# Two projection banks, four ring banks and new orders on every engine in a six-layer transformer kernel

### What is the reference?

```python
xn = _layernorm(x)
x = x + attn(xn, ...) + ffn(xn, ...)

def attn(x):                       # B, T, 16 heads of 8, latent of 32
    q = x @ Wq + bq
    k, v = split((x @ Wdown + bdown) @ Wup + bup)
    att = softmax(einsum('bthd,btgd->bthg', rope(q), rope(k)) / sqrt(8))
    return einsum('bthg,btgd->bthd', att, v) @ Wout + bout

def ffn(x):                        # 6 layers, 16 heads of 64, window of 32
    for i in range(6):
        x = attn_layer(shift_tokens(x), Wqkv[i], q_scale[i], k_scale[i], Wo[i]) + x
        x = ffn_layer(shift_tokens(x), g[i], bln[i], W1[i], b1[i], W2[i], b2[i]) + x

def attn_layer(x, Wqkv, qs, ks, Wo):
    q, k, v = heads(x @ Wqkv)
    q, k = rotate(l2norm(q) * qs), rotate(l2norm(k) * ks)
    # each window of 32 queries looks at its own 32 keys and the 32 before
    sim = where(mask, -max, einsum(q, k) * 8)
    return (softmax(sim) @ v) @ Wo

def ffn_layer(x, g, bln, W1, b1, W2, b2):
    a, gate = split(layernorm(x) * g + bln) @ W1 + b1
    return a * gelu(gate) @ W2 + b2
```

### Which lines change?

The projection pieces of a tile go to two banks in turn, and the ring has four banks (2 to 5). On TensorE, three of the four tiles of a turn are weighed in one piece of four parts, and the fourth stays in two pieces. The order of the steps within a turn is new on TensorE, ScalarE, VectorE and GpSimd, and the ring's order with them. The last piece of the second tile of the next unit and its rotations are now done a turn earlier, the steps of the norm chain are in places spread singly between those of the layer norm, and the copy of tokens to windows is moved for the next unit instead of this one. At the start, tile 5 is projected in full and the tokens of the first unit are transposed there; at the end, the first half's gated products stand between the steps of the second half's norm. In the diff, the bank's number modulo 2 in `squares` and `rotate`, the orders of ScalarE and GpSimd, and the starts of ScalarE and VectorE are left out.

```diff
@@ -60,15 +60,15 @@
 END_PARTS = ((0, 2), (2, 4))
 
 RING = (
-    [("y", -2, i) for i in range(0, 4)] + [("t", 0, i) for i in range(2, 4)] + [("p", -1, 0)] + [("xt", 0, 0)] + [("p", -1, 1)]
-    + [("y", -1, i) for i in range(0, 4)] + [("t", 1, i) for i in range(0, 4)] + [("m", 0, i) for i in range(0, 4)]
-    + [("t", 2, 0)] + [("ln", -1, 0)] + [("t", 2, 1)] + [("p", 0, i) for i in range(0, 2)] + [("t", 2, i) for i in range(2, 4)]
-    + [("y", 0, i) for i in range(0, 4)] + [("p", 1, i) for i in range(0, 2)] + [("xn", -1, 0)]
-    + [("y", 1, i) for i in range(0, 2)] + [("gate", -1, i) for i in range(1, 3)] + [("val", -1, 1)] + [("t", 3, 0)]
-    + [("val", -1, 2)] + [("t", 3, i) for i in range(1, 4)] + [("y", 1, i) for i in range(2, 4)]
-    + [("p", 2, i) for i in range(0, 2)] + [("t", 4, i) for i in range(0, 2)]
+    [("y", -2, i) for i in range(0, 4)] + [("t", 0, i) for i in range(0, 4)] + [("p", -1, i) for i in range(0, 2)]
+    + [("y", -1, i) for i in range(0, 4)] + [("t", 1, i) for i in range(0, 4)] + [("t", 2, i) for i in range(0, 2)]
+    + [("ln", -1, 0)] + [("t", 2, 2)] + [("p", 0, 0)] + [("xt", 1, 0)] + [("p", 0, 1)] + [("t", 2, 3)]
+    + [("y", 0, i) for i in range(0, 4)] + [("t", 3, 0)] + [("xn", -1, 0)] + [("m", 0, i) for i in range(0, 2)]
+    + [("p", 1, i) for i in range(0, 2)] + [("t", 3, 1)] + [("gate", -1, i) for i in range(1, 3)]
+    + [("y", 1, i) for i in range(0, 2)] + [("val", -1, i) for i in range(1, 3)] + [("t", 3, i) for i in range(2, 4)]
+    + [("m", 0, i) for i in range(2, 4)] + [("y", 1, i) for i in range(2, 4)] + [("p", 2, i) for i in range(0, 2)]
 )
-RINGS = 3
+RINGS = 4
 assert len(set(RING)) == len(RING)
 TILE_KEYS = ("t", "p", "y")
 UNITS = L * B
@@ -234,13 +234,13 @@
 
             ring_wait(nc.tensor, k, emptied, [key])
             r = ring_place(k, key)[0]
-            return ps[:, 3 + r, :], ring_full[r]
+            return ps[:, 2 + r, :], ring_full[r]
 
         def ring_read(eng, k, key):
 
             r, n = ring_place(k, key)
             eng.wait_ge(ring_full[r], n + 1)
-            return ps[:, 3 + r, :], ring_free[r]
+            return ps[:, 2 + r, :], ring_free[r]
 
         def ring_emptied(eng, k, kind, off, *parts):
@@ -322,10 +322,10 @@
 
             def turn(k):
                 next_rotary(k)
-                move_tokens(k, 0)
                 next_qk(k)
+                next_ffn(k)
                 next_joint(k)
-                next_ffn(k)
+                move_tokens(k, 1)
 
             tokens = x.rearrange("b (n p) d -> p (b n) d", p=P)
             sp.dma_start(xtok[:, 0:TILES, :], tokens[:, 0:TILES, :]).then_inc(S["x_loaded"], 16)
@@ -412,8 +412,8 @@
                 for n in range(n0, n1):
                     if t == 0 and b == 0:
                         pe.wait_ge(wqk_loaded[n], l * 16 + 16)
-                    wait(pe, S["prod_ready"], g * 4 + n - 2)
-                    mm(ps[:, (g * 4 + n) % 3, :], xsa[:, c:c + P], wqk[:, n * 512:(n + 1) * 512], start=True, stop=True).then_inc(S["qk_full"], 1)
+                    wait(pe, S["prod_ready"], g * 4 + n - 1)
+                    mm(ps[:, (g * 4 + n) % 2, :], xsa[:, c:c + P], wqk[:, n * 512:(n + 1) * 512], start=True, stop=True).then_inc(S["qk_full"], 1)
 
             def token_major(k, off):
 
@@ -586,95 +586,101 @@
                     last.then_inc(S["out_full"], 1)
 
             def turn(k):
-                weigh_tokens(k, -2, 0, 2)
-                proj(k, 1, 3, 4)
-                weigh_tokens(k, -2, 2, 4)
+                weigh_tokens(k, -2, 0, 4)
                 latent(k)
+                to_features(k, 0, 0, 2)
                 proj(k, 2, 0, 1)
-                to_features(k, 0, 2, 4)
+                to_features(k, 0, 2, 3)
                 attention_qkv(k)
+                to_features(k, 0, 3, 4)
                 probs_to_keys(k, -1, 0, 1)
-                token_major(k, 0)
+                proj(k, 2, 1, 2)
                 probs_to_keys(k, -1, 1, 2)
                 local_scores(k, 0, 0)
                 local_scores(k, 0, 1)
-                weigh_tokens(k, -1, 0, 2)
-                proj(k, 2, 1, 2)
-                weigh_tokens(k, -1, 2, 4)
                 proj(k, 2, 2, 3)
-                attention_out(k, 0, 7)
-                to_features(k, 1, 0, 2)
+                weigh_tokens(k, -1, 0, 4)
                 proj(k, 2, 3, 4)
-                attention_out(k, 7, 8)
-                proj(k, 3, 0, 1)
+                attention_out(k, 0, 4)
+                to_features(k, 1, 0, 1)
+                attention_out(k, 4, 5)
+                to_features(k, 1, 1, 2)
+                attention_out(k, 5, 6)
+                to_features(k, 1, 2, 3)
+                attention_out(k, 6, 8)
+                proj(k, 3, 0, 2)
                 attention_out(k, 8, 11)
-                proj(k, 3, 1, 2)
-                to_features(k, 1, 2, 3)
-                attention_out(k, 11, 16)
                 to_features(k, 1, 3, 4)
-                build_joint(k, 0)
-                proj(k, 3, 2, 3)
-                build_joint(k, 1)
-                proj(k, 3, 3, 4)
+                attention_out(k, 11, 12)
+                proj(k, 3, 2, 4)
+                attention_out(k, 12, 16)
+                to_features(k, 2, 0, 2)
                 local_scores(k, 1, 0)
                 local_scores(k, 1, 1)
-                to_features(k, 2, 0, 1)
                 to_tokens(k)
-                to_features(k, 2, 1, 2)
-                probs_to_keys(k, 0, 0, 2)
+                proj(k, 4, 0, 1)
                 to_features(k, 2, 2, 3)
+                probs_to_keys(k, 0, 0, 1)
+                token_major(k, 1)
+                probs_to_keys(k, 0, 1, 2)
+                proj(k, 4, 1, 2)
                 heads_to_features(k)
                 to_features(k, 2, 3, 4)
-                proj(k, 4, 0, 2)
-                weigh_tokens(k, 0, 0, 2)
+                weigh_tokens(k, 0, 0, 4)
                 local_scores(k, 2, 0)
-                weigh_tokens(k, 0, 2, 4)
+                to_features(k, 3, 0, 1)
                 local_scores(k, 2, 1)
-                probs_to_keys(k, 1, 0, 2)
                 proj(k, 4, 2, 3)
                 normed_to_features(k)
-                weigh_tokens(k, 1, 0, 2)
+                build_joint(k, 0)
+                proj(k, 4, 3, 4)
+                probs_to_keys(k, 1, 0, 2)
+                to_features(k, 3, 1, 2)
                 widen(k, "gate", 0)
                 widen(k, "gate", 1)
+                widen(k, "gate", 2)
                 widen(k, "val", 0)
-                widen(k, "gate", 2)
+                proj(k, 5, 0, 1)
+                weigh_tokens(k, 1, 0, 2)
+                proj(k, 5, 1, 2)
+                attention_project(k)
                 widen(k, "val", 1)
-                to_features(k, 3, 0, 1)
-                proj(k, 4, 3, 4)
                 widen(k, "val", 2)
-                attention_project(k)
-                narrow(k, 0, 1)
-                to_features(k, 3, 1, 2)
-                narrow(k, 1, 2)
-                proj(k, 5, 0, 1)
+                narrow(k, 0, 3)
                 to_features(k, 3, 2, 4)
-                narrow(k, 2, 3)
+                build_joint(k, 1)
                 weigh_tokens(k, 1, 2, 4)
                 local_scores(k, 3, 0)
                 local_scores(k, 3, 1)
+                proj(k, 5, 2, 3)
                 probs_to_keys(k, 2, 0, 2)
-                proj(k, 5, 1, 2)
-                to_features(k, 4, 0, 2)
-                proj(k, 5, 2, 3)
+                proj(k, 5, 3, 4)
 
             def first(k):
                 pe.wait_ge(S["ident_loaded"], 16)
                 keep_busy(WARM_UP)
                 input_to_features(0)
                 keep_busy(WARM_UP)
-                proj(k, 4, 0, 4)
+                proj(k, 4, 0, 1)
+                proj(k, 4, 1, 2)
+                proj(k, 4, 2, 3)
+                proj(k, 4, 3, 4)
                 input_to_features(1)
                 proj(k, 5, 0, 1)
                 input_to_features(2)
-                proj(k, 5, 1, 3)
+                proj(k, 5, 1, 2)
                 input_to_features(3)
-                to_features(k, 4, 0, 2)
+                token_major(k, 1)
+                proj(k, 5, 2, 3)
+                proj(k, 5, 3, 4)
 
             def end_joint(k, j, n0, n1):
 
                 t0, t1 = JOINT_PARTS[j]
                 if n0 == 0:
                     pe.wait_ge(S["prod_ready"], UNITS * TILES * 4)
+                    if j == 2:
+                        ring_emptied(pe, k, "y", -1, 0, 1, 2, 3)
                 for n in range(n0, n1):
                     e, p = n // PAIRS, n % PAIRS
                     if p == 0:
@@ -745,12 +751,11 @@
 
             def last(k):
                 end_joint(k, 0, 0, 8)
-                weigh_tokens(k, -2, 0, 2)
-                weigh_tokens(k, -2, 2, 4)
-                probs_to_keys(k, -1, 0, 2)
+                weigh_tokens(k, -2, 0, 4)
+                probs_to_keys(k, -1, 0, 1)
+                probs_to_keys(k, -1, 1, 2)
```

(213 more changed lines are left out.)

### What did one profiled run look like?

The page is one execution under the profiler, slowest core; times in us unless marked ns, Lnnn a source line. Parts: engine busy times, 40 slices in busy tenths (PEclk is TensorE's granted clock), DMA queues, the critical chain, the costliest instruction groups (busy, mean ns, idle before and its releaser), DMA issues.

```text
span 1688.2 us, 46234 instructions
## 1 busy us (share of the span) xinstructions
PE 1620.4 (96%) x19054; PEld 953.5 (56%) x19054; DVE 1504.3 (89%) x3026; ACT 1058.3 (63%) x1845; POOL 1151.8 (68%) x542
## 2 busy tenths in 40 slices
PE   5799999999999999999999999999999999999998
PEld 3555555555565565555555555556555555565556
DVE  7899989999799997999979999898988999899973
ACT  4657657566576575765756667658566566575653
POOL 3687666767767866678747686686765876667760
PEclk8999999999999999999999999999999999999999
DMA  4110110201102111011021010111100101101010
GB/s 130 43 26 2 26 38 18 51 15 26 26 2 54 26 40 25 2 26 40 15 51 29 11 26 2 54 26 40 26 17 11 50 2 26 39 2 26 14 39 26
DMA packets 78673, 48.34 MB, mean 29 GB/s; under 512 B 6240, under 2 KB 73984, under 8 KB 78464
## 3 DMA queue, kind: packets, MB, share of 16 engines
q1 hardware_dynamic: 78464, 45.38, 11.1%
HBM read 19.93 MB, written 1.05 MB: 12 GB/s over the span
## 4 chain that ended last, share of the span: by engine, by line
PE 75%; DVE 13%; POOL 5%; issue 4%; ACT 1%; DMA 0%; POOLq 0%; SPq 0%; DVEq 0%
PE banks L520 17%; PE banks L416 16%; PE banks L505 9%; PE banks L439 8%; PE banks L572 7%; PE banks L473 6%; PE banks L489 4%; PE banks L584 4%; POOL rot L1609 2%; DVE sm L1302 2%; DVE negm L1292 2%; DVE ss L1266 2%; PE banks L467 1%; DVE ms L1259 1%; POOL rot L1619 1%
## 5 line engine op out<-in xcount | busy, mean ns | idle before, releaser
L1619 POOL TENSOR_TENSOR rot<-rot,ny 128x1024 f32<-128x1024 f32 x191 | 364.2, 1908 | 320.3 <-DVE ny L1092 313.6
L1609 POOL TENSOR_TENSOR rot<-rot,ms 128x1024 f32<-128x1024 f32 x191 | 451.5, 2366 | 14.4 <-DVE ms L1259 14.4
L416 PE MATMUL banks<-wqk,xsa 128*128 128x512 f32 x768 | 400.5, 613 | 2.9 <-DMA wqk<-in_wqks 1.8
L520 PE MATMUL banks<-yT,mh 128*128 128x512 f32 x736 | 331.9, 593 | 0.0
L886 ACT ACTIVATE yT<-banks 128x512 f32<-128x512 f32 x384 | 215.2, 594 | 145.3 <-PE banks L505 143.6
L841 ACT ACTIVATE sq<-banks 128x512 f32<-128x512 f32 x384 | 226.0, 597 | 116.2 <-PE banks L416 115.2
L1629 POOL TENSOR_TENSOR pn<-sm,rinv 128x1024 f32<-128x1024 f32 x96 | 184.1, 1917 | 129.0 <-DVE rinv L1319 128.8
L1256 DVE TENSOR_TENSOR rot<-banks,tab 128x512 f32<-128x512 f32 x384 | 259.8, 677 | 13.7 <-ACT sq L841 13.3
L1259 DVE TENSOR_TENSOR ms<-banks,tab 128x512 f32<-128x512 f32 x384 | 261.9, 682 | 0.3 <-POOL rot L1609 0.2
L439 PEld LDWEIGHTS banks<-consts,rot 128*128 128x128 f32 x1536 | 179.8, 141 | 125.0 <-issue 80.7
L1266 DVE TENSOR_REDUCE ss<-sq 128x16 f32<-128x1024 f32 x192 | 231.9, 1211 | 17.4 <-ACT sq L841 17.4
(11 more groups left out here) (140 smaller groups left out, 2030.0 us busy)
## 6 DMA issues: line engine op xcount, KB each, us to landing
x_win<-x_tok SPq DMA_DIRECT2D x144, 128.0 KB, 2.5
wqk<-in_wqks SPq DMA_DIRECT2D x24, 256.0 KB, 2.9
wv_s<-in_wvt SPq DMA_DIRECT2D x6, 512.0 KB, 4.3
wo_s<-in_wo SPq DMA_DIRECT2D x6, 512.0 KB, 5.6
x_win<-x_tok SPq DMA_DIRECT2D x48, 64.0 KB, 2.1
x_win<-x_tok SPq DMA_DIRECT2D x48, 48.0 KB, 2.1
w_s<-in_w SPq DMA_DIRECT2D x6, 341.0 KB, 3.0
w_s<-in_w SPq DMA_DIRECT2D x6, 192.0 KB, 3.0
```

The lines of the kernel that those rows point to most:

```text
L416: mm(ps[:, (g * 4 + n) % 3, :], xsa[:, c:c + P], wqk[:, n * 512:(n + 1) * 512], start=True, stop=True).then_inc(S["qk_full"], 1)
L520: last = mm(ps[:, 7, :], mh[:, e, p, :], yT[:, e, p, :], start=(n == 0), stop=(n == 2 * PAIRS - 1))
L1609: g.tensor_tensor(rot[:, off % 2, heads, :], rot[:, off % 2, heads, :], ms[:, heads, :], ALU.add).then_inc(S["join_done"], 1)
L1619: g.tensor_tensor(rot[:, off % 2, heads, :], rot[:, off % 2, heads, :], ny[:, off % 2, heads].unsqueeze(2).to_broadcast([P, H, E]), ALU.mu ...
```

### How long did it take before?

| | |
|---|---|
| median of 3 runs | 1683.78 us (1683.52 to 1687.07) |
| the profiled execution | 1690.02 us, its span 1688.2 us |
| TensorE busy | 1620.4 us (96%) |
| VectorE busy | 1504.3 us (89%) |
| ScalarE busy | 1058.3 us (63%) |
| GpSimd busy | 1151.8 us (68%) |
| granted TensorE clock, mean | 0.994 |

### What did the forecast say?

The prediction took TensorE to bound the middle of the kernel, busy 266 of 270 us. Its sum: 1683.8 - 10 (weighing) - 2 (widening) - 1.5 (end) + 5 (two projection banks) = about 1675 us, range 1656 to 1696.

### Faster or slower?

New time over old: 1.0503, so slower.

The changed kernel takes 1771.64 us (median of 4 runs, 1765.26 to 1774.12), beside 1685.42 us of the kernel before (median of 4 as well). The ratio is 1.0503, 95% interval 1.0469 to 1.0537.

What follows compares the result with a forecast made beforehand.

Steps and rivals of the forecast that it cites:

- the allowance for the new order: Waits made by the new step order, set against the shorter widening wait; net gain counted 0.1 us a turn, 2 in all.
- The strongest way to the slower side: VectorE late for two of a turn's four tiles: TensorE loses 1.4 us a turn, 33 in all; near 1700; slower 0.29.
- The term itself: Two projection banks let TensorE run only two pieces ahead of VectorE instead of three; cost 4 to 6 us.
- Weighing in one piece: Three cut tiles a turn on TensorE, made whole, give back 0.1 to 0.2 us each, 10 us over 24 turns.
- The widening: It no longer follows the shifted scores directly; perhaps half its 1.39 us wait goes, net 0.1 us a turn, 2 in all.
- The end: Gated product laid between the second norm's steps comes 1 to 2 us sooner for a widening that waited 3.67 us.

### Why was the prediction wrong?

**The main cause.** The kernel is slower because the last step of the layer norm, four operations of VectorE on `xn`, now runs at the same time as a division (`pn`, the probabilities by their sums) and a join (`rot<-rot,ms`) on GpSimd, and is held up by them: 1237 ns an operation in place of 412, 3.6 us a turn longer than the 1.1 that the four take alone. TensorE waits for `xn` (48.1 us in all, 1.8 before), and in 17 of 23 turns its granted clock falls to half for some microseconds behind the gap (mean 0.977, 0.994 before). A turn takes 71.5 us in place of 67.9. Swapping the norm step with the inversion that sets off the division brought the time from 1771.6 to 1674.9 us; leaving every order as it is and making GpSimd wait for `xn` brought it to 1677.1.

**The rule behind it.** The Trainium skill, "SBUF — State Buffer", section "SBUF: two separate sides", says that VectorE and GpSimd share a pair of memory ports as an exclusive lock, and that of two operations that need it, whichever starts second waits for the other in full. The Trainium skill, in the section "Who interferes with whom" of the same page, names `tensor_scalar`, the operation in question, among those that can take the shared pair. The traces agree: alone an operation takes 0.34 us. Of the four in a turn the second starts 0.06 us behind GpSimd's division and ends 0.09 us behind its end, 1.93 us later, and the third, at most 2.386 us long, does the same with the join (2.36 us on average). The rotations, with one input in PSUM, and the reductions kept their durations (0.68 and 1.21 us in both kernels). That GpSimd would wait in its turn does not show: its division took 1.92 us on average in both kernels.

**The step that failed** is the allowance for the new order: "the new order makes waits of its own", which with the gain at the widening was set at a net 0.1 us a turn in the kernel's favour. The prediction treated VectorE's durations as fixed and looked only for a wait between TensorE and VectorE. It never set VectorE's new order beside GpSimd's. In the diff the two lines stood together: `invert_sums(k, 1)` directly ahead of `norm_tokens(k, 7, 8)`, where the kernel before had 2.7 us of other work (a norm step, a reduction and two rotation products) between them. The 3.6 us a turn and the clock were all missed, and the measured time lies 76 us above the range.

**The strongest way to the slower side** was named as the two projection banks, near 1700 us. That was the wrong mechanism: with two projection banks kept and only the collision taken away the kernel took 1674.9 us, and with three projection banks, three ring banks and the new orders, the collision left in, 1812.4 us, slower still. The term itself, 4 to 6 us, was set too low by the waits that show. TensorE's waits for VectorE's products before matmuls and weight loads were 0.5 and 16.7 us before, and 8.1 and 23.1 in the kernel with the swap: 7.6 us more before matmuls alone, 14 at most (the two counts overlap in time). What these waits cost the kernel was not measured by itself.

**Weighing in one piece** was to bring 10 us, 0.1 to 0.2 us for each cut that goes. This step held in size. In the changed kernel the weighing matmuls lie on TensorE for 208.4 us in place of 223.0. Cutting two of the three tiles again, on top of the swap, brought them from 209.5 to 216.2 us, 0.14 us a cut (0.27 at the one place read in the timeline). The kernel took 46 us more by it, most of that through new waits, so what a cut moves cost more than the cut.

**The widening** waited 9.6 us for the shifted scores before and 0.2 after. The prediction took half of one such wait of 1.39 us, 0.7 us a turn, and let new waits take back all but 0.1. That row was the longest of 12 such waits in the 23 turns with a widening: 9.6 us in all, nearly all of which went.

**The end.** The widening that had waited 3.67 us for VectorE's gated product waits 0.39 now (TensorE's timeline, kernel after):

```profile
...
1751.56 0.66 PE L735 MATMUL banks<-xn,w_s 128*85 128x256 f32 x2 [0.39 <-DVE gl L1534]
...
```

From the last turn's joint product to the end, the kernel with the swap takes 91.7 us and the one before 93.1, a gain of 1.4 us where 1.5 was forecast.

**The start** was not in the sum at all. The first joint product comes at 97.1 us in the kernel with the swap, at 101.6 us before: 4.4 us sooner. What in the new start brings this was not tested.

With the collision taken away, the kernel took 1674.9 us where the sum of these terms had said 1675. That the two meet is partly luck. In the profiled executions the kernel with the swap is 12.0 us shorter than the one before: 6.2 us in the 22 turns (TensorE busy 10.4 us less, idle 4.2 us more), where 10 + 2 - 5 = 7 was forecast, 1.4 us at the end, where 1.5 was, and 4.4 us at the start, where nothing was. The sum was also taken from 1683.8 us, and in the rounds of that run the kernel before took 1686.3.

### What carries over to other kernels?

When the order of one engine changes, read the new order against the engines that share something with it, not only against those that wait for it: here a short VectorE `tensor_scalar` on SBUF beside a long GpSimd operation took as long as the long one, while reductions and operations with an input in PSUM kept their time. A run of several such operations can be held once by each GpSimd operation that starts meanwhile, so put it ahead of the step that sets GpSimd going, or make GpSimd wait. A maximum far above the minimum in one group of a profile is the sign to look for: it stood in the kernel before already (336 and 791 ns). In this kernel, where TensorE is busy 96% of the time, a gap of 2 us a turn cost more than itself, since in 17 of 23 turns the clock fell behind it.

### What did the runs show of the hardware?

- VectorE's operation on `xn` (128x128 float32, SBUF to SBUF) took 0.34 us alone and at most 2.386 us beside GpSimd. Another `tensor_scalar` of VectorE, in the norm chain (`ss<-ss`, 128x32), took between 0.12 and 1.85 us in the kernel before. GpSimd's own operations did not lengthen on average (division 1.917 and 1.918 us, join 2.366 and 2.359, before and after): here VectorE alone paid.
- After idle times of 1.85 and 0.63 us, 0.6 us of work apart, TensorE's granted clock was 0.52 and 0.63 in the next two stretches of 2 us. Over the span, by the mean clocks, this cost about 30 us beside 49 us of added idle time. It did not follow each gap: in 6 of 23 turns the clock stayed at 1.00, and in the run with three projection and three ring banks, where TensorE idled 29.5 us for `xn` in place of 48.1, its mean was 0.993.
- Adding a wait on GpSimd of about 1.1 us a turn made the kernel 95 us faster than the changed one.
